# The score stage in static steps of four edge tiles, with row tables in a ring of eight and bfloat16 parts

**Profile.** How to read it: one execution, slowest core, us unless ns; L and a number is a source line. 1 busy time by engine, 2 the same in 40 slices (tenths; PEclk the granted TensorE clock), 3 DMA queues, 4 the chain that set the end, 5 groups by cost and what they waited for, 6 DMA issues and landing times. The chain is left out here.

```text
span 5412.0 us, 95402 instructions
## 1 busy us (share of the span) xinstructions
PE 4493.0 (83%) x17934; PEld 3443.4 (64%) x17934; DVE 3983.1 (74%) x8790; ACT 1379.7 (25%) x3891; POOL 2259.8 (42%) x2668
## 2 busy tenths in 40 slices
PE   4997995777888899999999804888888886699999
PEld 3665784556666666767776602566666665588888
DVE  4665894666677777778777768899999999644544
ACT  2332342222333333333333302000000001222222
POOL 1221785777777777777777040000000004312222
PEclk9998997555555555555555555999999996599999
DMA  5656453888898999999999411766665554311111
GB/s 191 218 196 228 148 159 115 284 286 299 291 300 300 305 307 305 311 306 314 311 311 301 113 28 54 208 202 201 185 183 173 167 160 135 120 35 39 37 37 37
DMA packets 460354, 1068.80 MB, mean 197 GB/s; under 512 B 62289, under 2 KB 256366, under 8 KB 447230
## 3 DMA queue, kind: packets, MB, share of 16 engines
q1 hardware_dynamic: 370910, 644.05, 38.8%
q0 software_dynamic: 89376, 423.99, 22.6%
HBM read 729.41 MB, written 338.40 MB: 197 GB/s over the span
## 5 line engine op out<-in xcount | busy, mean ns | idle before, releaser
L958 POOL DMA_INDIRECT score_hg<-d_h,score_sring x1568 | 1499.2, 956 | 463.8 <-issue 437.1
L1071 PE MATMUL score_p_hd<-score_hw,score_mt 128*128 128x264 f32 x3936 | 1228.6, 463 | 0.0
L1342 PE MATMUL sum_p_o<-sum_x,sum_mm 128*128 128x264 f32 x3936 | 998.2, 397 | 185.8 <-DVE sum_x L1312 146.8
L1071 PEld LDWEIGHTS score_p_hd<-score_hw,score_mt 128*128 128x128 f32 x3936 | 925.6, 320 | 222.5 <-issue 180.5
L1063 PE MATMUL score_p_enc<-score_ew,score_ea 12*128 12x256 f32 x1968 | 778.0, 494 | 295.9 <-DVE score_mt L974 262.1
L1342 PEld LDWEIGHTS sum_p_o<-sum_x,sum_mm 128*128 128x128 f32 x3936 | 709.2, 190 | 474.8 <-issue 377.9
L1063 PEld LDWEIGHTS score_p_enc<-score_ew,score_ea 12*128 12x128 f32 x1968 | 489.2, 307 | 538.8 <-issue 538.8
L1043 ACT ACTIVATE score_rel<-score_p_enc 128x512 f32<-128x512 f32 x984 | 587.7, 597 | 889.0 <-PE score_p_enc L1063 716.8
L1001 DVE TENSOR_TENSOR score_pr<-score_rel,score_p_hd 128x512 f32<-128x512 f32 x984 | 670.4, 681 | 27.4 <-PE score_p_hd L1071 12.7
L1016 DVE TENSOR_REDUCE score_red<-score_pr 128x16 f32<-128x512 f32 x984 | 625.8, 677 | 0.2 <-issue 0.2
L1451 POOL TENSOR_TENSOR acc_acc<-acc_acc,edge_ex 128x256 f32 (+1 forms) x98 | 78.6, 833 | 1310.2 <-DMA edge_ex<-d_x 1310.2
(11 more groups left out here) (215 smaller groups left out, 4710.4 us busy)
## 6 DMA issues: line engine op xcount, KB each, us to landing
d_g<-score_hg POOLq DMA_DIRECT2D x98, 2112.0 KB
sum_hg<-d_g SPq DMA_DIRECT2D x392, 528.0 KB, 3.7
score_hw<-d_hw SPq DMA_DIRECT2D x492, 264.0 KB
score_dstb<-in_dst_row SPq DMA_DIRECT2D x492, 128.0 KB
d_hw<-node_hsp SPq DMA_DIRECT2D x14, 1848.0 KB, 6.4
score_hg<-d_h,score_sring POOLq DMA_INDIRECT x1568
node_x<-in_x SPq DMA_DIRECT2D x16, 896.0 KB, 5.8
d_h<-node_h SPq DMA_DIRECT2D x14, 924.0 KB, 8.7
```

Of the source, the lines that this page charges most:

```text
L958: nc.gpsimd.indirect_dma_start(hg[:, k, j, :], None, t["d_h"][:, :], bass.IndirectOffsetOnAxis(sring[:, u % 2, j:j + 1], 0)).then_inc(gat[ ...
L1071: last = nc.tensor.matmul(p_hd[:, p, k, 0:CX], mt[:, u, e], hw[:, u, part, :], start=(part == 0), stop=(part == 1))
L1342: last = nc.tensor.matmul(p_o[:, u, 0:CX], mm[:, v, k, :], x[:, v, k, :], start=(k == 0), stop=(k == GT - 1))
```

**Starting point.**

| what | value |
| --- | --- |
| median of 3 runs (lowest to highest) | 5405.92 us (5395.7 to 5408.36) |
| profiled execution, its own time | 5413.26 us |
| its span | 5412.0 us |
| busy TensorE / VectorE / ScalarE / GpSimd | 4493.0 / 3983.1 / 1379.7 / 2259.8 us |
| granted TensorE clock, mean | 0.747 |
| granted clock, 1000 to 3060 us | 0.50 |
| busy TensorE, VectorE, GpSimd from 2000 to 3000 us | 932.99 / 782.96 / 755.55 us |
| DMA share from 2000 to 3000 us | 0.93, 307 GB/s |

**Reference program.**

```python
xn = _layernorm(x)
h = (xn @ W.T).reshape(n, H, D)                    # H = 8 heads, D = 32
alpha = einsum('ehd,hd->eh', h[src], a_src) + einsum('ehd,hd->eh', h[dst], a_dst)
enc = relu(edge_attr @ edge_W.T + edge_b).reshape(-1, H, D)
alpha = alpha + sum(enc * h[dst], axis=-1)
# leaky relu, softmax over the edges of each dst, weighted sum of h[src] per dst,
# then the mixer, two residual sums, and the expert network
```

**Modification.** The score stage becomes 98 static blocks of 16 tiles. Each block has ten units of two tiles: eight for its own four groups, each against the node block of the group's first edge, and two for an extra step in which the group that reaches into node block i meets that block. Between 492 dynamic steps of two units (984) and 98 blocks of ten (980) the number of units hardly differs. h and the edge features are split in three bfloat16 parts instead of two float32r ones: six products with K = 128 and two with K = 36 per unit, for four with K = 128 and two with K = 12. The row table of a node block is loaded once into a ring of eight, and once more for the extra step, instead of once a step. A new serial part, `make_tables`, prepares destinations relative to the node block and the numbers of the extra steps. The store of a gathered batch and the copy of the source scores move from GpSimd to ScalarE, which also issues the block's five loads; target and source scores become the 33rd and 34th column of the reduction. In the node pass GpSimd does the subtractions of the split.

```diff
-        hsp = f.sb("hsp", [P, 2, BL, 2, C + H], F32R)
+        hsp = f.sb("hsp", [P, 2, BL, 3, C + H], BF16)
+        rest = f.sb("rest", [P, 2, C + H])
...
                                                ALU.max, ALU.add)
-                dve.wait_ge(h_hi_s, m + 1)
-                nc.vector.tensor_tensor(hsp[:, u, b, 1, :], h[:, u, b, 0:C + H], hsp[:, u, b, 0, :].bitcast(F32),
-                                        ALU.subtract).then_inc(h_lo_s, 1)
                 nc.vector.scalar_tensor_tensor(k[:, w, :], p_kv[:, w, 0, :], 0.0, ex[:, w, 0, :],
...
-            run(pool, NB, 2, body)
+                    m, w = i * BL + b, (u * BL + b) % 2
+                    pool.wait_ge(h_hi_s, m + 1)
+                    pool.sem_inc(r.pool_hold, 1)
+                    if since(m, 2):
+                        pool.wait_ge(h_lo_s, m - 1)
+                        pool.sem_inc(r.pool_hold, 1)
+                    nc.gpsimd.tensor_tensor(rest[:, w, :], h[:, u, b, 0:C + H], hsp[:, u, b, 0, :],
+                                            ALU.subtract).then_inc(rest_s, 1)
+                    if since(m, 1):
+                        last_part(m - 1, 1 - w, u if b else 1 - u, (b - 1) % BL)
+                    if b == 3 and (not isinstance(i, int) or i < NB - 1):
+                        close(i + 1, 1 - u)
+            def last_part(m, w, u, b):
+                pool.wait_ge(h_mid_s, m + 1)
+                pool.sem_inc(r.pool_hold, 1)
+                nc.gpsimd.tensor_tensor(hsp[:, u, b, 2, :], rest[:, w, :], hsp[:, u, b, 1, :],
+                                        ALU.subtract).then_inc(h_lo_s, 1)
...
+            def middle(m, w, u, b):
+                act.wait_ge(rest_s, m + 1)
+                nc.scalar.copy(hsp[:, u, b, 1, :], rest[:, w, :]).then_inc(h_mid_s, 1)
...
+def make_tables(nc, t, r, ph):
...
+            sp.dma_start(firsts[:, :], t["first"].broadcast_to([NX, T // GT])).then_inc(loaded, 16)
+            sp.dma_start(lasts[:, :], t["final"].broadcast_to([NX, T // GT])).then_inc(loaded, 16)
...
+            nc.gpsimd.indirect_dma_start(xrow[:, :], None, t["dst_row"].rearrange("o (k n) -> (o k) n", n=W),
+                                         bass.IndirectOffsetOnAxis(at_u[:, 0:1], 0)).then_inc(x_in, 16)
...
+            V.tensor_tensor(loc[:, :, :], drow[:, :, :], w0f[:, :, None].broadcast_to([NW, G, W]),
+                            ALU.subtract).then_inc(loc_s, 1)
...
+def edge_scores(nc, t, r, ph, al, spare):
...
-        hw = f.sb("hw", [P, UE, 2, CX], F32R)
-        dstb = f.sb("dstb", [P, UE, W], I16)
-        ea = f.sb("ea", [3 * EF, UE, W], F32R)
-        mt = f.sb("mt", [P, UE, W], F32R)
+        hw = f.sb("hw", [P, RW, 3, CX], BF16)
+        hwx = f.sb("hwx", [P, 2, 3, CX], BF16)
+        dl = f.sb("dl", [P, 2, BW + W], I16)
+        ea = f.sb("ea", [9 * EF, 2, BW + W], BF16)
+        mt = f.sb("mt", [P, 2, W], BF16)
         rel = f.sb("rel", [P, 2, 2 * C])
-        pr = f.sb("pr", [P, 2, 2 * C])
-        ad = f.sb("ad", [P, 2, GT * H])
-        red = f.sb("red", [P, 2, GT * H])
-        ew = f.sb("ew", [3 * EF, C], F32R)
+        pr = f.sb("pr", [P, 2, 2, H, D + 2])
+        red = f.sb("red", [P, 2, GP * H])
+        redx = f.sb("redx", [P, 2, GT * H])
+        ew = f.sb("ew", [9 * EF, C], BF16)
         src = f.sb("src", [P, T], U32)
         sring = f.sb("sring", [P, 2, GP], U32)
-        hg = f.sb("hg", [P, RB, GP, CX])
+        hg = spare[:, 0:RB * GP * CX].rearrange("p (b k c) -> p b k c", b=RB, c=CX)
         p_enc = f.ps("p_enc", [P, 2, 2 * C])
         p_hd = f.ps("p_hd", [P, 2, 2, 512])
...
+        def units(i):
+            for n in range(UN):
+                yield n, i * UN + n, n % 2
...
+            for w in range(NW):
+                if w >= RW:
+                    done = sp.value_load(ph.num[0:1, 2 * w + 1:2 * w + 2], min_val=1, max_val=NBL * UN)
+                    sp.wait_ge(hd_s, done)
+                    sp.sem_inc(r.hold, 1)
+                sp.dma_start(hw[:, w % RW, :, :], t["d_hw"][w * P:(w + 1) * P, :].rearrange("p (a c) -> p a c", a=3)
+                             ).then_inc(hw_in, 16)
+                sp.wait_ge(hw_in, 16 * (w + 1))
...
                 for j in range(GP):
...
+                    if j == GP // 2 and (not isinstance(i, int) or i < NBL - 1):
                         if since(i, 1):
...
+                            pool.wait_ge(gat[(u - 1) % RB], (turn * 2 + u // RB - (1 if k == 0 else 0)) * (16 * GP) + 16 * GP)
+                            pool.sem_inc(r.pool_hold, 1)
+                        indices(i + 1, (u + 1) % 2)
                     nc.gpsimd.indirect_dma_start(hg[:, k, j, :], None, t["d_h"][:, :],
                                                  bass.IndirectOffsetOnAxis(sring[:, u % 2, j:j + 1], 0)).then_inc(gat[k], 16)
...
+            def onehot(i, u, turn, j):
...
+                o = BW if j < 0 else j * W
+                nc.vector.tensor_scalar(mt[:, (u + j + 1) % 2, :], dl[:, u % 2, o:o + W], r.jcol[:, 0:1], None,
+                                        ALU.is_equal).then_inc(mt_s, 1)
+            def multiply(m, v):
                 dve.wait_ge(hd_s, m + 1)
                 dve.wait_ge(rel_s, m + 1)
...
+                if since(m, 2):
                     dve.wait_ge(red_s, m - 1)
...
+                nc.vector.tensor_tensor(pr[:, v, :, :, 0:D], rel[:, v, :].rearrange("p (k h d) -> p k h d", k=2, d=D),
+                                        p_hd[:, v, :, H:CX].rearrange("p k (h d) -> p k h d", d=D), ALU.mult).then_inc(pr_s, 1)
+            def reduce(n, m, v, u):
+                dve.wait_ge(pr_s, m + 1)
+                dve.wait_ge(ad_s, m + 1)
+                o, d, k = (redx, D + 1, n) if n < XU else (red, D + 2, n - XU)
+                nc.vector.tensor_reduce(o[:, u % 2, k * 2 * H:(k + 1) * 2 * H],
+                                        pr[:, v, :, :, 0:d].rearrange("p k h d -> p (k h) d"), AX.X, ALU.add).then_inc(red_s, 1)
+            def add_extra(i, u):
+                e = dve.value_load(ph.num[0:1, bass.ds(i * 2, 1)], min_val=0, max_val=T // GT - 1)
+                dve.wait_ge(red_s, i * UN + XU)
+                dve.wait_ge(add_s, i * 2 + 1)
+                dve.sem_inc(r.hold, 1)
+                sl = al[:, bass.ds(e * (GT * H), GT * H)]
+                nc.vector.tensor_tensor(sl, sl, redx[:, u % 2, :], ALU.add).then_inc(add_s, 1)
...
+            def body(i, u, turn):
+                for n, m, v in units(i):
+                    if n % XU == 0:
+                        j = n // XU
+                        if j < BS:
+                            onehot(i, u, turn, j)
+                        elif not isinstance(i, int) or i + 1 < NBL:
+                            onehot(i + 1, (u + 1) % U, turn + (u + 1) // U, -1)
+                    multiply(m, v)
+                    if n == 0:
+                        if since(i, 1):
+                            reduce(UN - 1, m - 1, 1 - v, u - 1)
+                            add_block(i - 1, u - 1)
+                    else:
+                        if n == XU + 1 and since(i, 1):
+                            dve.wait_ge(add_s, i * 2 + 1)
+                        reduce(n - 1, m - 1, 1 - v, u)
+                        if n == XU:
+                            add_extra(i, u)
...
+            def load(i, b):
+                nc.scalar.dma_start(dl[:, b, 0:BW], t["d_loc"][None, bass.ds(i * BW, BW)].broadcast_to([P, BW])).then_inc(dl_in[b], 16)
+                nc.scalar.dma_start(dl[:, b, BW:BW + W], t["d_xloc"][None, bass.ds(i * W, W)].broadcast_to([P, W])).then_inc(dl_in[b], 16)
+                nc.scalar.dma_start(ea[:, b, 0:BW], t["d_ea"][:, bass.ds(i * BW, BW)]).then_inc(dl_in[b], 16)
+                e = act.value_load(ph.num[0:1, bass.ds(i * 2, 1)], min_val=0, max_val=T // GT - 1)
+                nc.scalar.dma_start(ea[:, b, BW:BW + W], t["d_ea"][:, bass.ds(e * W, W)]).then_inc(dl_in[b], 16)
+                nc.scalar.dma_start(hwx[:, b, :, :], rows(t["d_hw"], i).rearrange("p (a c) -> p a c", a=3)).then_inc(dl_in[b], 16)
+            def relu(m, v):
+                act.wait_ge(enc_s, m + 1)
+                if since(m, 2):
+                    act.wait_ge(pr_s, m - 1)
+                nc.scalar.activation(rel[:, v, :], p_enc[:, v, :], ACT.Relu).then_inc(rel_s, 1)
+            def target(m, v):
                 act.wait_ge(pr_s, m + 1)
...
+                nc.scalar.copy(pr[:, v, :, :, D:D + 1].rearrange("p k h o -> p k (h o)"), p_hd[:, v, :, 0:H]).then_inc(ad_s, 1)
+            def origin(n, m, v, k):
+                if since(m, 2):
+                    act.wait_ge(red_s, m - 1)
+                nc.scalar.copy(pr[:, v, :, :, D + 1:D + 2].rearrange("p k h o -> p k (h o)"),
+                               hg[:, k, 2 * (n - XU):2 * (n - XU) + 2, C:CX]).then_inc(as_s, 1)
+            def body(i, u, turn):
+                k = u % RB
+                for n, m, v in units(i):
+                    if n == XU:
```

(224 more changed lines are left out.)

85 lines of the change are left out of this document (31 added, 54 removed).

**Effect.** New time over old: 1.0088, so slower.

The changed kernel took 5453.08 us (median of 4 runs, 5429.04 to 5465.45) against 5402.89 us before (5395.7 to 5408.36): a ratio of 1.0088 with a 95% interval of 1.0051 to 1.0126. It is slower by 50 us, where 98 us less had been forecast (5305 us), and lies just outside the range. The profiled execution (span 5427.7 us) was the quickest of the four; its span is only 15.7 us longer than that of the profile before (5412.0 us).

What follows compares the result with a forecast made beforehand. Score stage bound shared by GpSimd's gathers and TensorE behind them; minus 160 us there, against 30 us tables and 10 us feature split, made minus 120 us; 20 us back for ScalarE's bursts gave 5305 us, range 5230 to 5450.

Steps and rivals of the forecast that it cites:

- the bursts of six transfers: Score stage, ScalarE: issuing these transfers among its relus was given 20 us of added time.
- about 20 us per block, still hidden behind GpSimd: Score stage, TensorE: with bfloat16 products nearer 0.25 us, a block's matmuls stay hidden behind GpSimd's gathers.
- The rest of the sum: Score stage minus 160 us, against tables 30 us and feature split about 10 us: minus 120 us.
- GpSimd as the bound: Score stage: store and copy leave GpSimd, 0.9 us per batch; about 20.2 us each, stage 2172 to about 2010 us.
- a rival of 0.31 us: Score stage, TensorE: matmuls stay at 0.31 us, block 25 us, kernel about 5720 us; chance of slower overall 0.15.
- The clock: TensorE in the score stage: clock 0.50 after the last gather; the opposing case has it staying at 0.50.
- The tables: New serial part before the scores: some five dependent transfers and twenty small operations, an estimated 30 us added.
- the longer feature split: Feature split: one more cast of 5.41 us, a like subtraction and more bytes, about 10 us added.
- the node pass: Node pass, before the score stage: taken as unchanged.

**Why the prediction was wrong.**

**The main cause.** The change moved the loads of a block to ScalarE's queue and issues five of them in one burst in front of a relu. That holds ScalarE about 5 us, and as relu (ScalarE), product (VectorE) and the copy of the target scores (ScalarE, which frees TensorE's output) form a chain with two buffers, VectorE then stands 3.7 us on average (2.8 to 5.5), once in each of the 96 blocks with such a burst; in the one looked at closely, TensorE stands 3.3 us. With only these five issues spread one per unit the kernel took 5282.19 us instead of 5453.08; with five more small transfers added to the burst it took 5683.54. So the burst's bunching cost 171 us and turned a gain of 2.2% into a loss of 0.9%.

The Trainium skill, page TensorE: Matmul & The Clock Gate, section on the architectural detail of the array, says that ScalarE and VectorE work strictly in order. The changed kernel's trace agrees: in one block, the relu whose input was there at 2019.5 us started only behind the last of the issues, at 2021.89.

**The step that failed.** The forecast gave 20 us back "for the bursts of six transfers that ScalarE must now issue among its relus". The term was on the list and was too small by a factor of eight or nine: bunching alone cost 171 us, about 1.8 us for each of the 96 bursts. The forecast gave no working for it; 20 us are 0.2 us a block, less than one issue (0.34 us), which would fit an engine with slack, and ScalarE is busy for only 8 of 20 us per block. What counts is the slack of the chain it sits in. Ten units of 1.97 us at the clock 0.50 make 19.7 us, GpSimd's sixteen gathers with their index copy make about 20.2 (with the issues spread the block took 20.17 us; with the burst, 21.73): half a microsecond of slack against a stall of more than three. The same sum was in the forecast ("about 20 us per block, still hidden behind GpSimd"), and there it should have said that nothing more fits. The rest of the sum held: without this term it came to 120 us less than the kernel before, and with the five issues spread the kernel took 126 us less.

**GpSimd as the bound.** The claim that GpSimd's gathers bound the stage, that taking the batch store and the score copy off it brings a block to 20.2 us, and that the stage falls from 2172 to about 2010 us, was right about the floor and wrong about reaching it. With the issues spread the stage took 2003.9 us and GpSimd issued a gather every 1.245 us; leaving a third of the large products out in addition changed nothing (5282.29 us). In the changed kernel as it was, GpSimd waited 90.8 us in 1000 for ScalarE's copies, and the stage took 2156.9 us.

**The matmuls.** The forecast put a bfloat16 product near 0.25 us, against a rival of 0.31 us and 2.5 us for a unit of eight, which would have made 5720 us. At the clock 0.50 a unit took 1.97 us for eight matmuls, so the 0.25 was right and the rival fell. With the issues spread, leaving a third of the large products out gained nothing, so the products alone did not make the kernel slow. Behind a stall they count: with the burst kept, leaving them out brought the kernel from 5453.08 to 5350.76 us.

**The clock.** The forecast named no clock but 0.50. In the changed kernel it was 0.69 from 1500 to 2500 us, 0.50 behind each stall and up to 1.00 again at different points: a block at 0.50 took 22.5 us, one at 0.83 took 20.4. Slow units behind it make the stall dearer, but the clock isn't the cause by itself: with the issues spread it was 0.72, hardly higher, and the 171 us were gone. The same page of the Trainium skill, section on oscillation, describes waits that bring the clock down again and again. The changed kernel's trace agrees in so far as the clock was 0.50 from 2 to 4 us after the held relu in all 96 blocks with a burst; but with the issues spread it fell as often (47 times from 1500 to 2500 us, against 46), and in the block looked at closely it had fallen 5 us ahead of the burst, so the stall isn't all that brings it down. That the runs of the changed kernel spread over 36 us, and those with spread issues over 5, would fit blocks that depend on where the clock rises; this was not tested.

**The serial parts.** The tables were put at 30 us and took 20.8; the longer feature split at 10 us and took 13.3; the node pass was taken as unchanged, and what lies between the split and the tables grew by 2.5 us. Together 37 us against 40. Softmax (+9.3 us) and weighted sums (-15.9 us) were not forecast; their code hardly differs, and why they moved stays open.

**What to carry to other kernels.**

Price a transfer's issue where it stands in its engine's order, not by the engine's busy share: ask what waits for the instruction behind it, and how much slack that chain has against the true bound of the period. Issue transfers one at a time between the pieces of work, above all when they move from an engine that had nothing else to do onto one inside a chain with two buffers. When two engines have nearly equal periods (19.7 and 20.2 us here), treat any new serial piece on either as fully exposed.

**What the runs showed of the hardware.**

- In the burst shown, five issues on ScalarE's queue took 0.34, 1.42, 0.77, 0.56 and 0.36 us, and about 1.3 us passed over the register read between the third and the fourth. The second, right behind the issue of a 512 KB transfer to 128 partitions, was the dearest: 1.37 us in the median of 98. With the five spread over units the same one took 0.34 us in the median. At the start of the stage it also stood right behind the 512 KB one and took 0.45 us, so what makes it dear stays open.
- The granted clock was not higher where TensorE was busier. In the kernel before, with float32r products, TensorE was gapless from 3000 to 3060 us at a clock of 0.50. With six large bfloat16 products per unit, at 745 us busy in 1000 (the changed kernel) and 801 (issues spread), the clock rose to 1.00 for part of most blocks and its mean was 0.69 and 0.72. With four of them, at 746 (burst kept) and 779 (issues spread), it was 0.50 throughout. Why is not shown.
- A gather of 128 rows on GpSimd took 0.95 us and 0.3 us before it, one every 1.245 us over 796 in 1000 us, once nothing held it up.
